# Separate banks for the last two layers, a padded router, and a split first and last chunk in a gated four-layer block

**Profiler page.** One profiled execution on the slowest core, in us unless ns is written; L12 is line 12 of the kernel. 1 busy time (PEld: TensorE's weight loads), 2 busy tenths in 40 slices (PEclk: granted clock), 3 DMA queues, 4 the chain that ended last, 5 costly groups with the idle time before them and its releaser, 6 DMA issues.

```text
span 123.6 us, 2043 instructions
## 1 busy us (share of the span) xinstructions
PE 109.2 (88%) x602; PEld 77.2 (62%) x602; DVE 84.3 (68%) x316; ACT 72.4 (59%) x151; POOL 42.8 (35%) x50
## 2 busy tenths in 40 slices
PE   7885997989999999699999979999999997489851
PEld 5562664344667887367978747879757775257620
DVE  0069759979889979997999999746976453422001
ACT  0520284486652976855988895889575766362160
POOL 2045594706875403977210296010202100204000
PEclk9998599999999999999999999999999999855999
DMA  3689990000000000000000100000100000100001
GB/s 78 195 327 361 285 220 27 0 0 3 0 5 0 3 0 0 0 5 3 0 0 0 42 5 3 0 0 3 48 0 0 3 0 0 42 5 0 0 0 42
DMA packets 5435, 5.27 MB, mean 43 GB/s; under 512 B 1056, under 2 KB 4512, under 8 KB 5360
## 3 DMA queue, kind: packets, MB, share of 16 engines
q1 hardware_dynamic: 4560, 4.27, 12.6%
q10 hardware_dynamic: 864, 0.86, 2.1%
HBM read 4.61 MB, written 0.52 MB: 42 GB/s over the span
## 4 chain that ended last, share of the span: by engine, by line
PE 73%; DMA 8%; ACT 6%; DVE 6%; issue 3%; ACTq 1%; DVEq 0%
PE psY L1308 13%; PE psG L1259 11%; PE psU L1272 9%; DMA w_kv<-in_ctx_kv 8%; PE psL L1362 6%; PE psG L1131 4%; PE psC L1292 4%; PE psA L1234 2%; PE psL L1368 2%; PE psL L1347 2%; PE psL L1149 2%; PE psA L1246 2%; PE psL L1203 2%; PE psL L1208 1%; PE psL L1377 1%
## 5 line engine op out<-in xcount | busy, mean ns | idle before, releaser
L1259 PE MATMUL psG<-xnTB,w_gate 128*128 128x256 f32 x64 | 17.4, 394 | 0.0
L1308 PE MATMUL psY<-w_down,hid 128*128 128x128 f32 x128 | 17.1, 280 | 0.0
L1272 PE MATMUL psU<-xnTB,w_up 128*128 128x256 f32 x64 | 16.9, 387 | 0.0
L1308 PEld LDWEIGHTS psY<-w_down,hid 128*128 128x128 f32 x128 | 15.5, 191 | 1.7 <-issue 1.4
L580 DVE TENSOR_TENSOR glu<-gated,psU 128x512 f32<-128x512 f32 x16 | 10.9, 681 | 4.2 <-PE psU L1272 4.1
L994 ACT ACTIVATE gated<-psG 128x512 f32<-128x512 f32 x16 | 9.5, 594 | 6.3 <-PE psG L1259 6.2
L1259 PEld LDWEIGHTS psG<-xnTB,w_gate 128*128 128x128 f32 x64 | 11.0, 190 | 3.4 <-issue 2.2
L237 POOL TENSOR_TENSOR prod<-attn,kv 128x1024 f32<-128x1024 f32 x4 | 9.4, 2360 | 10.3 <-DVE attn L420 10.3
L588 DVE TENSOR_TENSOR hid<-glu,psC 128x512 f32<-128x512 f32 x16 | 10.9, 681 | 2.8 <-PE psC L1292 2.7
L280 POOL TENSOR_TENSOR rstdC<-mvC,neg_half 128x2 f32<-128x2 f32 x4 | 2.8, 696 | 28.2 <-DVE mvC L379 28.2
L1272 PEld LDWEIGHTS psU<-xnTB,w_up 128*128 128x128 f32 x64 | 11.3, 190 | 1.7 <-issue 0.4
(11 more groups left out here) (163 smaller groups left out, 217.2 us busy)
## 6 DMA issues: line engine op xcount, KB each, us to landing
X<-in_x SPq DMA_DIRECT2D x4, 128.0 KB, 6.7
w_gate<-in_experts_in SPq DMA_DIRECT2D x1, 512.0 KB, 8.2
w_up<-in_experts_in SPq DMA_DIRECT2D x1, 512.0 KB, 10.1
w_down<-in_experts_out SPq DMA_DIRECT2D x1, 512.0 KB, 9.8
ctxM<-in_ctx_m SPq DMA_DIRECT2D x1, 512.0 KB, 7.4
out<-X SPq DMA_DIRECT2D x4, 128.0 KB, 1.8
w_head<-in_head SPq DMA_DIRECT2D x1, 384.0 KB, 6.7
w_kv<-in_ctx_kv ACTq DMA_DIRECT2D x1, 384.0 KB, 10.4
```

The costliest lines, as they stand in the source:

```text
L1259: ins = T.matmul(psG[:, q * CT:(q + 1) * CT], w_gate[:, pair * P:(pair + 1) * P], xnT["B"][:], start=True, stop=True)
L1272: ins = T.matmul(psU[:, q * CT:(q + 1) * CT], w_up[:, pair * P:(pair + 1) * P], xnT["B"][:], start=True, stop=True)
L1308: ins = T.matmul(psY[:, t * D:(t + 1) * D], hid[:, k % 2, q * CT + t * P:q * CT + (t + 1) * P], w_down[:, 2 * k + q, :], start=first, stop ...
```

**Starting point.**

| what | us |
|---|---|
| median of three runs (range) | 124.12 (123.32 to 125.1) |
| profiled execution: its own time, its span | 125.41, 123.6 |
| busy: PE, VectorE, ScalarE, GpSimd | 109.2, 84.3, 72.4, 42.8 |
| share of PE in the chain that ended last | 73% |
| first chunk's layer A added to x (VectorE, line 453), start | 21.14 |
| last chunk's C begins (transposes, line 1319), start | 105.04 |

**Task.**

```python
x = x + tanh(g_xattn[0]) * L0_xattn(ln(x), ctx)   # A: per token, 8x8 attention between the DK axes, over 16 heads
x = x + tanh(g_ffn[0])   * L0_ffn(ln(x))          # B: router, 16 experts of inner width 64, top 4 in top 2 of 4 groups
x = x + tanh(g_xattn[1]) * L1_xattn(ln(x), ctx)   # C: softmax((ln(x) W.T + b) (ctx W.T + b).T) ctx, by sequence of 64
x = x + tanh(g_ffn[1])   * L1_ffn(ln(x))          # D: gelu(ln(x) U1 V1 + b1) U2 V2 + b2, 512 wide, rank 32
```

**Change tried.** It makes these changes together. C and D get a bank each (psL0 and psL1), and C of a chunk waits for C of the one before. The last chunk's two tiles become two units of their own in C and D, the second with other banks. The router's parts are padded with zeros from 48 to 128 rows; their splitting moves to GpSimd, and several of the router's steps are merged. C works on 128 keys at a time, with -1e30 on those of the other sequence. The first chunk's K and V come by tile, and the value sums of its second tile are done by eight accumulating products on TensorE. For chunks 2 and 3 GpSimd folds the second tile's score product once. For the last two units U2 V2 is one matrix, computed beforehand. Two loads are issued earlier, and all engines' orders are written anew.

```diff
+USIZES = (2, 2, 2, 1, 1)
+UNITS = len(USIZES)
+ALONE = UNITS - 2
+FOLD = (2, 3)
-ROUTER_OPS = 20
+ROUTER_OPS = 13
+SHARED = 8
-        select_s = sb("select_s", [PARTS * EXPERTS, EXPERT_PAIRS, P], BF16)
+        select_s = sb("select_s", [P, EXPERT_PAIRS, P], BF16)
-        r_parts = sb("r_parts", [P, TILES, PARTS, EXPERTS], BF16)
-        combT = sb("combT", [PARTS * EXPERTS, CT], BF16)
+        r_parts = sb("r_parts", [P, TILES, PART_SLOTS, EXPERTS], BF16)
+        combT = sb("combT", [P, CT], BF16)
...
+        def bankC(u):
+            return psQ if u == UNITS - 1 else psL0
+
+        def bankD(u):
+            return psA if u == UNITS - 1 else psL1
...
+            nc.gpsimd.memset(beo[:], MASKED).then_inc(s_masked, 1)
+            nc.gpsimd.memset(r_parts[:, :, PARTS:, :], 0.0).then_inc(s_padded, 1)
...
+            def score_pieces(c):
...
+                nc.gpsimd.tensor_copy(high, score).then_inc(s_high, 1)
+                pool.wait_ge(s_high, c + 1)
+                nc.gpsimd.tensor_tensor(rest, score, high, ALU.subtract).then_inc(s_middle, 1)
+                nc.gpsimd.tensor_tensor(middle, score, high, ALU.subtract).then_inc(s_middle, 1)
+                pool.wait_ge(s_middle, 2 * (c + 1))
+                nc.gpsimd.tensor_tensor(low, rest, middle, ALU.subtract).then_inc(s_low, 1)
...
             def b_pair_sums(c):
...
-                V.tensor_tensor(r_pairs[:, :, 0:3], ch[:, :, 0:3], ch[:, :, 1:4], ALU.add).then_inc(s_router, 1)
-                V.tensor_tensor(r_pairs[:, :, 3:5], ch[:, :, 0:2], ch[:, :, 2:4], ALU.add).then_inc(s_router, 1)
-                V.tensor_tensor(r_pairs[:, :, 5:6], ch[:, :, 0:1], ch[:, :, 3:4], ALU.add).then_inc(s_router, 1)
...
+                V.tensor_tensor(r_pairs[:, 0:SIZES[c] * GROUPS], first, second, ALU.add).then_inc(s_router, 1)
...
-                V.tensor_scalar(r_keep[:], r_rank[:], float(TOP_GROUPS), None, ALU.is_lt).then_inc(s_router, 1)
...
-            def b_score_high(c):
-            def b_score_middle(c):
-            def b_score_low(c):
-            def b_chosen(c):
...
             def b_chosen_parts(c):
-                after(c, 20)
+                dve.wait_ge(s_marked, FIRST[c + 1])
                 dve.wait_ge(s_low, c + 1)
...
+                for t in range(SIZES[c]):
+                    marked = r_marked[:, t * EXPERTS:(t + 1) * EXPERTS].unsqueeze(1).to_broadcast([P, PARTS, EXPERTS])
+                    ins = V.scalar_tensor_tensor(r_parts[:, t, 0:PARTS, :], marked, TAKEN, score_parts[:, t, :, :],
+                                                 ALU.is_equal, ALU.mult)
...
+            def a_value_share(c):
+                dve.wait_ge(s_attn1, 1)
+                value_product(V, 0, 1, attn1[:], slice(0, SHARED)).then_inc(s_vshare, 1)
...
+                if c == 0 and t == 1:
+                    by_j = prod2[:, t, :].rearrange("p (a j) -> p j a", j=DK)
+                    for j in range(DK):
+                        ins = T.matmul(psA[:, t * P:(t + 1) * P], by_j[:, j, :], ident, start=j == 0, stop=j == DK - 1)
...
-            def c_xT(c):
-                pe.wait_ge(s_x2, c + 1)
...
-                if c >= 1:
-                    pe.wait_ge(s_x4, c)
...
+            def c_xT(u):
...
+                if 1 <= u < UNITS - 1:
+                    pe.wait_ge(s_x3, u)
...
-                    for s in range(2):
-                        at = t * P + s * SEQ
-                        tok = CT * c + at
-                        ins = T.matmul(psL0[s * SEQ:(s + 1) * SEQ, CT + t * SEQ:CT + (t + 1) * SEQ], xnT["C"][:, at:at + SEQ],
-                                       keysT[:, tok:tok + SEQ], start=True, stop=True)
+                    at, tok = slot(u, t) * P, (UFIRST[u] + t) * P
+                    ins = T.matmul(bankC(u)[:, CT + t * P:CT + (t + 1) * P], xnT["C"][:, at:at + P],
+                                   keysT[:, tok:tok + P], start=True, stop=True)
...
+            def w2_product(c):
...
+                for f in range(FF_CHUNKS):
+                    ins = T.matmul(psY[:, f * D:(f + 1) * D], v1_s[:, FF + f * P:FF + (f + 1) * P], v2_g[0:RANK, :],
+                                   start=True, stop=True)
+                ins.then_inc(s_w2P, 1)
+
+            def d_w2(f, u):
+                pe.wait_ge(s_ff, FF_CHUNKS * u + f + 1)
+                ins = T.matmul(bankD(u)[:, CT:CT + D], ff[:, f, slots(u)], w2[:, f, :], start=f == 0, stop=f == FF_CHUNKS - 1)
...
+            b_down(3, 3)
+            d_q(0, 1)
+            c_xT(3)
+            d_q(1, 1)
+            c_xT(4)
+            c_scores(3)
             d_v2(1)
...
+            c_scores(4)
...
+            d_ff(0, 2)
+            c_pT(3)
+            c_pT(4)
+            d_ff(1, 2)
+            c_av(3)
+            c_av(4)
+            warm_tail(0)
+            d_q(0, 2)
+            d_q(1, 2)
+            warm_tail(1)
             d_v2(2)
...
+            d_xnT(3)
+            d_xnT(4)
+            d_ff(0, 3)
...
+            d_w2(3, 4)
             warm_tail(2)
             warm_tail(3)
             warm_tail(4)
             warm_tail(5)
             warm_tail(6)
             warm_tail(7)
-            d_xnT(3)
-            d_ff(3)
-            d_q(3)
-            d_v2(3)
```

More of the change, by code:

```diff
@@ L1 @@
 from contextlib import ExitStack
+from itertools import accumulate
 import numpy as np
@@ L28 @@
 EXPERT_PAIRS = EXPERTS // 2
-STEPS = EXPERT_PAIRS // 2
+PER_STEP = tuple(4 // n for n in SIZES)
+STEPS = tuple(EXPERT_PAIRS // n for n in PER_STEP)
+STEP0 = tuple(accumulate(STEPS, initial=0))
+W = tuple(n * P for n in SIZES)
+FOLD = (2, 3)
+FOLDS = tuple(sum(n in FOLD for n in range(c)) for c in range(CHUNKS + 1))
+USIZES = (2, 2, 2, 1, 1)
+UNITS = len(USIZES)
+UFIRST = tuple(accumulate(USIZES, initial=0))
+UW = tuple(n * P for n in USIZES)
+ALONE = UNITS - 2
+TWO = tuple(sum(n == 2 for n in SIZES[:c]) for c in range(CHUNKS + 1))
 ROUTED_SCALE = 2.5
 EPS = 1e-5
-MASKED, TAKEN = -1e30, -3e30
+MASKED, TAKEN, ABSENT = -1e30, -3e30, 3e30
 PARTS = 3
+PART_SLOTS = P // EXPERTS
 FF, RANK = 512, 32
@@ L134, in program @@
         attn1 = sb("attn1", [P, PAIRS_IJ])
+        folded = sb("folded", [P, HEADS * PAIRS_IJ // 2])
         prod2 = sb("prod2", [P, TILES, HEADS * PAIRS_IJ])
@@ L217, in rows, with sizes, first, urows @@
         def rows(c):
-            return X[:, TILES * c:TILES * (c + 1), :].rearrange("p t d -> p (t d)")
-        score = psQ[:, 256:256 + TILES * PAIRS_IJ]
+            return X[:, FIRST[c]:FIRST[c + 1], :].rearrange("p t d -> p (t d)")
+        def sizes(n):
+            return SIZES if n in "AB" else USIZES
+        def first(n):
+            return FIRST if n in "AB" else UFIRST
+        def urows(u):
+            return X[:, UFIRST[u]:UFIRST[u + 1], :].rearrange("p t d -> p (t d)")
+        def slot(u, t=0):
+            return (UFIRST[u] + t) % TILES
+        def slots(u):
+            return slice(slot(u) * P, slot(u) * P + UW[u])
+        def earlier_unit(u):
+            return u if u <= ALONE else u - 1
+        def bankC(u):
+            return psQ if u == UNITS - 1 else psL0
+        def bankD(u):
+            return psA if u == UNITS - 1 else psL1
+        score = psQ[:, 256:256 + TILES * PAIRS_IJ]
+        kvP = (psL0[:], psL1[:], psY[:], psC[:])
+        def query(c, t):
+            return psY[:, 0:D] if c == 0 and t == 1 else psQ[:, t * D:(t + 1) * D]
+        def keys_ready(c, t):
+            return t + 1 if c == 0 else SIZES[0] + c
+        def ffP(h, u):
+            if u < ALONE:
+                return psL1
+            return ((psU, psC), (psY, psL0))[u - ALONE][h]
         erec = psQ[:, 384:384 + TILES * DK]
@@ L495, in b_group_ties @@
-            def b_group_ties(c):
-                after(c, 9)
-                V.copy_predicated(r_gt[:], earlier_s[:], r_ge[:]).then_inc(s_router, 1)
+                after(c, 5)
+                gs = r_gs[:, 0:SIZES[c] * GROUPS].rearrange("p (t g) -> p t g", g=GROUPS)
+                other = gs.unsqueeze(2).to_broadcast([P, SIZES[c], GROUPS, GROUPS])
+                own = gs.unsqueeze(3).to_broadcast([P, SIZES[c], GROUPS, GROUPS])
+                square = lambda ap: ap.rearrange("p (t g f) -> p t g f", f=GROUPS, g=GROUPS)
@@ new lines, in b_mask_experts, with b_top_experts @@
+            def b_mask_experts(c):
+                after(c, 10)
+                V.tensor_tensor(by_group(r_masked[:, 0:SIZES[c] * EXPERTS]), r_choice[:, 0:SIZES[c] * GROUPS, 0, :], spread(r_pen[:, 0:SIZES[c] * GROUPS], c), ALU.add).then_inc(s_router, 1)
+            def b_top_experts(c):
+                after(c, 11)
+                for t in range(SIZES[c]):
+                    ins = V.max(r_top[:, t, :], r_masked[:, t * EXPERTS:(t + 1) * EXPERTS])
+                ins.then_inc(s_router, 1)
@@ L552, in b_chosen_parts, with b_cut_top, b_mark_chosen @@
+            def b_cut_top(c):
+                after(c, 12)
+                V.memset(r_top[:, 0:SIZES[c], TOP_K:8], ABSENT).then_inc(s_router, 1)
+            def b_mark_chosen(c):
```

(202 more changed lines are left out.)

1094 lines of the change are left out of this document (533 added, 561 removed).

**Predicted.** TensorE and VectorE, both nearly full in fixed order, bound the middle; an engine-to-engine chain the end; DMA and first attention the start. Terms 1.9 + 1.4 + 1 + 2 + 2 + 1.1 = 9.4 us: 124.1 to 114.7, range 109.5 to 120.

**Outcome.** Change in run time: -6.9%.

The kernel after takes 115.64 us (115.61 to 115.80), the kernel before 124.61 us (123.32 to 125.81) in the same comparison: ratio 0.9315, 95% interval 0.9232 to 0.9399, or 9.0 us less. The profiled execution after took 115.63 us with a span of 113.8.

What follows compares the result with a forecast made beforehand.

Steps and rivals of the forecast that it cites:

- Transposes no longer behind the warming products: Tail: the last rows' transposes, ready at 113.42 us but started at 115.31, go ahead of most warming products; 1.9 us.
- U2 V2 folded: Tail: from u2 product to last addition 1.88 us; the folded product needs about 0.5 after the last gelu; 1.4 us.
- Layer D of the third chunk fills gaps: Tail: the third chunk's layer D fills gaps of the last chunk's layer C; 1 us, an estimate.
- Padding: Middle: the spread's weight loads waited 2.6 us for issue; padded to full rows, 2 us of these come back.
- VectorE's relief: Middle: VectorE loses eight operations a chunk like the 183 ns one; of 4.8 us in four chunks, 2 reach the end.
- The first chunk forward by 1.1 us: Start: value sums on TensorE and half a product on VectorE bring the first chunk's output forward by 1.1 us.
- The forecast rival: Middle: GpSimd's added splitting and folding holds up the chosen parts, 10.7 us against 9.4, near 125.4; slower given 0.05.
- The other warning: Tail: the kernel ends later still if the late warming products outlast the output; no size given.

**Why the total came out right though half of its terms did not.**

**The main cause.** The change took TensorE's time out of the middle of the kernel, from layer B's first expert product to its last down product, and in the kernel after TensorE paces that middle: 78.2 us became 68.3. Two parts of the change carry most of that, each shown by a run.

- The router's padding from 48 to 128 rows. With the padding alone the kernel before went from 124.54 to 122.11 us; without it the kernel after went from 115.64 to 119.02. With 48 rows TensorE's weight loads waited for issue 2.6 us in all ahead of the spread (the products that spread the router's weights to the experts), and the down products behind it lost time too; with 128 rows these waits went and the down products got shorter. The Trainium skill, "TensorEngine Tiling (Array Packing)", Key Properties, says that "Changing tiling mode (not just tile) drains the TensorE". The traces fit that: the waits, up to 0.4 us each, stood at the change from 128 to 48 rows and went with the padding. That 48 rows count as another mode, and that a drain is what they waited for, no run here shows by itself.
- The third chunk's layer D no longer stands in the middle but beside the last chunk's layer C. Products of its shapes put back into that middle, with nothing waiting for them, made it 3.2 us longer and left the tail as it was. That is its price beside the other parts of the change: in the kernel before, with most of it left out, the middle lost only 1.3 us and the kernel took the same time (124.47 against 124.81 us), as the spread then waited 0.9 us longer for VectorE. In the tail no time was to be saved by leaving it out: with most of it gone there the tail grew by 1.1 us, as the clock fell. The order that allows it is the other half: with the last chunk's C put behind that D on all engines, the tail grew by 7.6 us, about half of it at half clock, and the kernel took 124.50 us, as long as before. The change's separate banks make that order possible.

Taken out of the kernel after, the padding (3.4 us) and the moved layer D (3.2) are worth 6.6 us of the middle's 9.8; put into the kernel before one at a time, 2.4 and 1.3. Whole-tile products in layer C make 0.9: with its products by 64 rows again the middle of the kernel after was that much longer. The rest, at least 2.3 us, is not separated: by the records of its products it lies in the new order, which took away waits around C's products (TensorE stood idle 1.5 us before two kinds of them in the middle before, none after), and in products that prepare weights.

**The predicted terms.**

- *Transposes no longer behind the warming products, 1.9 us.* Right: rows ready to transpose waited 1.89 us before and 0.16 after, so 1.7.
- *U2 V2 folded, 1.4 us.* Nearly: from the last gelu to the last addition 2.35 us became 1.15, so 1.2.
- *Layer D of the third chunk fills gaps, 1 us.* The mechanism was right, the size was not: it was priced as a gap filled in the tail, while its worth was the 3.2 us that it gave back in the middle. In the tail it was not free for the other engines: the last chunk's C took 8.5 us instead of 6.05, and still 7.9 with TensorE's share of that D left out, since ScalarE's two table loads and that D's gelus stand in its way (waits of 0.79 and 1.15 us where it had waited 0.03). So the tail shortened by only 1.1 us.
- *Padding, 2 us.* The mechanism was right and the size low: 2.4 us alone, 3.4 in the company of the other parts. The forecast counted the waits ahead of the spread and not what followed it: putting 48 rows back cost 1.0 us in the down products.
- *VectorE's relief, 2 us.* This step failed as far as it was tried, at letting 2 us reach the end because "TensorE is just as full": of two full engines one set the pace. With the four splitting operations a chunk, half of the eight counted, back on VectorE, the kernel after took 115.75 us, the same. The merged steps, the other half, were not undone. As VectorE held up the kernel before once TensorE had less to do there, its relief may be part of what let TensorE's savings count; that stays open. And the price was wrong: a 183 ns operation that depends on nothing near it cost VectorE 38 ns of busy time, because such operations start 0.1 us apart and overlap. The Trainium skill, "VectorE: DVE Perf Modes", The DRAIN you can't avoid, says that an operation that is not held starts earlier than the flush of the one before would let it; this trace agrees.
- *The first chunk forward by 1.1 us.* This step failed: it priced the value sums on TensorE at nearly nothing. They took 4.0 us, layer A's addition came at 21.73 us instead of 21.14, and the first expert product 1.1 us later than before, 2.8 to 3.3 us in traces where TensorE's half speed at the start lasted as long as in the trace before, or longer. With the sums on VectorE that addition came at 20.36 us, yet the kernel took 116.13 us, no less: the granted clock fell to half in two stretches, and the first up product started later. So the term was out of reach by this edit alone.

That 114.7 us was forecast and 115.64 came is in good part luck. By stages the forecast took 4.3 us off the tail, 4 off the middle and 1.1 off the start; the traces show 1.1 and 9.8 us off the tail and the middle, and 1.1 us more at the start. The middle gave 5.8 us more than was counted, and that made up for the 3.2 and 2.2 us missing at the two ends. What was right in kind is the padding, the transposes, the folded product and the sign of the moved layer D.

**The forecast rival** was GpSimd holding up the router's parts. It did not happen: with GpSimd relieved of the splitting the time stayed. The other warning, that the late warming products might outlast the output, came true by a little: they ended at 113.61 us, when the last output had landed at 112.91. The span ended 0.9 us after that landing, in the kernel before 0.4 us after, so about 0.5 us is theirs, an estimate from the two traces; a run with fewer of them was not made.

**What to carry to other kernels.**

When two engines look full, find which one paces the stage before pricing either: add work to one of them, with nothing waiting for it, and see whether the stage grows one for one. Here TensorE's did (3.2 us for 3.2); work put back on VectorE did not (16 operations, 0.6 us of busy time, no change). Products on 48 rows among products on 128 cost more than their own time here, so try padding where the padded rows cost nothing; and work of the pacing engine is best moved to where the pace is set by a chain through others, as long as it stands beside that chain and not in it.

**What the hardware showed unexpectedly.**

Twice, work taken off TensorE was followed by a fall of its clock, which took back what was gained or more. With one chunk's layer D left out of the tail, TensorE was busy for 0.31 of 2 us from 102 us on, the granted clock was 0.50 (1.2 of 2.4 GHz) from 106 to 110 us, and the tail took 1.1 us longer; with eight products left out of the start, TensorE was busy 0.63 of 2 us and then ran at 0.50 in two stretches. In the kernel before, too, the clock fell in the tail (0.83 on average from 103.85 us on), and the kernel after shows 1.00 in all three stages. At the start, how long TensorE ran at half speed made 2 us between traces whose start is the same in the program (first expert product at 26.80 and at 28.97 us), with the inputs there as early. The eight products that sum values took 16 weight loads and 4.04 us, 0.25 us for each pair of load and product, where their 128 columns elsewhere take about half (the down products: 14.3 us for 128, 0.11 us each); their weights are read with a stride of 8 elements, which is the likely reason, but it was not tried.
